# Head of the first layer: four column tiles for its second matmul, early stack copies, x loaded by SP, and a spectral mix in two halves

## The chip, the cores and the metric

The kernel runs on one core of a Trainium2 chip. The metric is device time in microseconds (us), lower is better. TensorE (PE) multiplies matrices into PSUM; VectorE (DVE), ScalarE (ACT) and GpSimd (POOL) work elementwise; SyncE (SP) issues DMAs. POOL issues DMAs too. Each engine runs its own program in order and waits on semaphores, so whatever stands behind a waiting instruction waits as well.

## The reference

Two layers, each `x = x + f(groupnorm(x))`, on x of shape (8, 8, 256, 256). Only the first layer is touched here. In short:

```python
h = gconv1x1(concat(x_grouped, grid), fc0)        # 4 groups, 2+2 -> 10 channels each
for i in range(4):
    xf = rfft2(h)                                 # only 24 x 12 modes are kept
    h1 = irfft2(einsum('bgixy,gioxy->bgoxy', xf_modes, w_spectral[i]))
    h  = h1 + gconv1x1(h, w[i])
    if i < 3: h = gswish(h, beta[i])
h = gswish(gconv1x1(h, fc1), beta[3])             # 10 -> 128 per group
return gconv1x1(h, fc2)                           # 128 -> 2 per group
```

The second layer is a state-space scan over 4096 tokens per image (a Mamba block); it takes the time from about 8790 us to the end of the span.

## The kernel before

`fno_stage` runs the first layer in a hardware loop over the 8 batch elements. All activations of one element lie in the tile `h`, 80 partitions (4 groups x 2 image halves x 10 channels) by 32768 pixels. A batch has these parts, and every engine's program passes through them in the same order.

*fc0.* SP loads x in chunks, VectorE normalizes them, TensorE multiplies, ScalarE writes `h`.

*Four spectral layers* (`pe_layer`, `act_layer`, and the loops over l on VectorE and POOL). TensorE transposes `h` in blocks and applies the column transform (`transposes`, `columns`, L263 to L287); VectorE and ScalarE copy the transposes out (L434), ScalarE collects the columns in F1 (L439), VectorE transposes F1 (L638). TensorE makes the kept modes (L302); ScalarE copies them, scaled, to `fr` (L458); VectorE negates the imaginary part (L642) and mixes the channels: four products (L649) and two sums (L652) over the whole `tmp`, then `osn` (L665, L666) and one `o_ready`. TensorE transforms back in y (L316, L318), one of ten output channels after another, with `i_ready` for every two; ScalarE (groups 0 and 1, L462, L463) and VectorE (groups 2 and 3, L676, L677) copy the rows into the lowest part of `rowW`. The other 96 rows of `rowW` hold copies of the pointwise weights: rows 30 to 127 by POOL in one copy behind `g_ready` (L519), rows 0 to 29 by VectorE (L672). Then TensorE multiplies `rowW` by `h` (L330) in 32 pairs of blocks and ScalarE writes `h` back (L472; in the last layer L469).

*The final part* (fc1, fc2, residual). It goes in 16 units of 2048 pixels, 4 blocks of 512 each. fc1 is done in bf16 pieces: VectorE splits a unit of `h` into three pieces in four steps (`split_step`), and SP copies them into one of two `stack` tiles in 24 DMAs (`move`, L246: 12 of piece 0, 8 of piece 1, 4 of piece 2). A step is one group of one block. TensorE's order is

```python
fc1(kk + (i + 2) // STEPS, (i + 2) % STEPS)   # L412: two steps ahead; at a unit's start it waits for the stack
if i % 2:
    fc2(kk, i)                                # L414: steps i - 1 and i
```

ScalarE applies Silu to each step (L507) and fc2 gives a PSUM bank with partitions 32g + 2i + half. VectorE adds bias and x in place in `xr` (`residual`, L711), in the order

```python
split_step(u + 1, 0); split_step(u + 1, 1)
residual(u, 0)
split_step(u + 1, 2); split_step(u + 1, 3)
residual(u, 1); residual(u, 2); residual(u, 3)
```

and `split_step(u, 0)` waits until all copies of unit u-1 have landed. POOL loads x into the two halves of `xr` (L532, 1024 pixels each, 4 DMAs) and stores the result (L539); a load waits for the store of the same half. `tmp`, `rowW`, the stacks and `xr` share the tile `scratch`. SP ends the batch by waiting for the stores.

## Time and profile before

| | |
|---|---|
| timed runs | 22674.31 to 22681.35 us, median 22679.94 (3 runs) |
| profiled execution | 22642.88 us, its span 22641.3 us |
| busy in the span | PE 69%, DVE 70%, ACT 57%, POOL 64% |
| first layer, mean per batch | about 1093 us, 8 batches |
| mean granted TensorE clock | 0.776 |

A timeline row gives the start from the span's beginning, the duration (of merged instructions together), the engine (SPq is SP's queue of DMA issues), the line in the kernel, the operation, what is written and read, and how many were merged. What stands in brackets is the idle time of the engine before it, and what ended it. A window row gives the length of a stretch and each engine's busy time in it, then the granted clock, the DMA engines' share and GB/s.

### The profile page before, as it was taken

The page shows a single profiled execution, that of the slowest core. Times are in us where ns is not written, and L with a number is a line of the kernel's source. Part 1 is how long each engine was busy: PE and PEld are TensorE (multiplying, and loading weights), DVE is VectorE, ACT ScalarE, POOL GpSimd, SP SyncE. Part 2 cuts the span into 40 slices and gives each one's busy share as a digit, 9 for nine tenths or more (in the row PEclk, how much of TensorE's full clock was granted, in tenths as well). Part 3 has the DMA queues.
Part 4 walks back from the last instruction along what each step waited for, and adds up shares of the span by engine and source line. Part 5 has one row for each costly group of instructions (what it writes and reads, how often), then busy time and mean ns, then how long its engine had stood idle before and what let it go on. Part 6 is the DMA issues. An engine that isn't in the chain of part 4 may idle for free.

```text
span 22641.3 us, 307594 instructions
## 1 busy us (share of the span) xinstructions
PE 15719.2 (69%) x79038; PEld 5359.2 (24%) x79038; DVE 15823.6 (70%) x13701; ACT 12827.4 (57%) x17451; POOL 14506.1 (64%) x7792
## 2 busy tenths in 40 slices
PE   6878777778777776666666666666666666666666
PEld 4242425152424241111111111111111111111111
DVE  3333323333333333999999999999999999999999
ACT  4646455555555554555555555555555555655655
POOL 0202020202020112999999999999999999999999
PEclk8988888889888887776767777767767767777667
DMA  0203030302021213545544554545555544554544
GB/s 23 64 21 69 16 71 14 76 15 70 20 67 24 61 29 99 165 165 164 165 165 163 166 165 164 166 165 163 166 165 163 167 164 163 167 165 162 167 165 156
DMA packets 838844, 2651.22 MB, mean 117 GB/s; under 512 B 172441, under 2 KB 208545, under 8 KB 828833
## 3 DMA queue, kind: packets, MB, share of 16 engines
q1 hardware_dynamic: 771488, 2599.19, 36.6%
q0 software_dynamic: 65536, 33.78, 0.8%
q14 instruction: 1412, 11.56, 0.2%
q8 instruction: 408, 6.68, 0.1%
HBM read 2296.23 MB, written 50.59 MB: 104 GB/s over the span
## 4 chain that ended last, share of the span: by engine, by line
DVE 22%; issue 20%; POOL 11%; ACT 4%; DVEq 2%; PE 1%; POOLq 0%; DMA 0%; SPq 0%; ACTq 0%
DVE hs L1581 16%; POOL hc L1530 7%; DVE drive L1570 6%; POOL drive L1539 3%; ACT PSM L1327 1%; ACT L1327 1%; POOL dtx L1549 1%; PE PSM L1161 1%; DVEq L1580 1%; PE PSM L1178 0%; ACT L1435 0%; DVE ta L1604 0%; DVEq L1578 0%; ACT L1406 0%; ACT wm L1438 0%
## 5 line engine op out<-in xcount | busy, mean ns | idle before, releaser
L1581 DVE TENSOR_TENSOR_SCAN hs<-PSM,carry,drive 128x512 f32<-128x512 f32 x8208 | 9921.7, 1262 | 577.1 <-ACT PSM L1327 388.0
L1530 POOL TENSOR_TENSOR hc<-hs,cb 128x1024 f32<-128x1024 f32 x4104 | 9579.3, 2364 | 454.7 <-DVE hs L1581 424.5
L1161 PE MATMUL PSM<-hc,ident_m 64*64 64x512 f32 x32808 | 6411.6, 867 | 4574.4 <-POOL hc L1530 4552.8
L1327 ACT ACTIVATE PSM<-dt_,a_neg 128x512 f32<-128x512 f32 x8208 | 5563.8, 687 | 4039.1 <-DVE hs L1581 3966.9
L1539 POOL TENSOR_TENSOR drive<-dtx,bb 128x1024 f32<-128x1024 f32 x1539 | 3639.0, 2365 | 0.0
L1161 PEld LDWEIGHTS PSM<-hc,ident_m 64*64 64x64 f32 x32808 | 1222.3, 170 | 9323.0 <-issue 9314.6
L1570 DVE TENSOR_TENSOR drive<-PSM,bb 128x1024 f32<-128x1024 f32 x2565 | 3064.8, 1199 | 311.3 <-ACT PSM L1339 253.4
L519 POOL COPY scratch<-wcur 96x7840 f32<-96x7840 f32 x32 | 215.0, 6719 | 4186.2 <-DVE Gs L638 4186.2
L507 ACT ACTIVATE Gs<-PSF,b1sp,sp_f 128x1024 f32<-128x1024 f32 x1536 | 1793.1, 1201 | 1279.7 <-PE PSF L383 1279.4
L398 PE MATMUL PSF<-Gs,wmix 128*32 128x512 f32 x6144 | 2068.0, 620 | 1.0
L711 DVE SCALAR_TENSOR_TENSOR scratch<-PSF,b_s,scratch 128x512 f32<-128x512 f32 x512 | 384.4, 751 | 2200.8 <-PE PSF L398 2200.8
L330 PE MATMUL PSF<-h,scratch 128*80 128x256 f32 x8192 | 1823.3, 386 | 106.5 <-DVE scratch L677 106.5
L434 DVE COPY scratch<-PSF 128x640 f32<-128x640 f32 x512 | 422.1, 824 | 1917.3 <-PE PSF L272 1917.3
L539 POOL DMA_DIRECT2D x_dram<-scratch x1024 | 540.1, 532 | 1705.5 <-DVE scratch L711 1559.3
L532 POOL DMA_DIRECT2D scratch<-in_x_dram x1024 | 553.1, 542 | 1587.6 <-DMA x_dram<-scratch 775.0
L383 PE MATMUL PSF<-scratch,w_s 120*128 120x512 bf16 x4096 | 1144.9, 405 | 573.2 <-DMA scratch<-h 372.6
L330 PEld LDWEIGHTS PSF<-h,scratch 128*80 128x80 f32 x8192 | 1250.7, 153 | 680.4 <-DVE scratch L677 121.9
L472 ACT ACTIVATE h<-PSF,spb,sp_r 80x1024 f32<-80x1024 f32 x768 | 918.4, 1200 | 371.8 <-PE PSF L330 371.3
L398 PE MATMUL PSF<-z_last,wmix 128*32 128x512 f32 x2048 | 1078.9, 653 | 0.0
L1333 ACT COPY carry<-hs 128x4 f32<-128x4 f32 x2051 | 399.7, 195 | 773.3 <-DVE hs L1581 762.0
L383 PEld LDWEIGHTS PSF<-scratch,w_s 120*128 120x128 bf16 x4096 | 326.8, 100 | 1746.7 <-issue 1499.4
L362 PE MATMUL PSF<-scratch,w_s 128*80 128x512 f32 x1024 | 512.3, 664 | 293.3 <-DVE scratch L631 293.3
(183 smaller groups left out, 14125.9 us busy)
## 6 DMA issues: line engine op xcount, KB each, us to landing
bb<-bc_dram SPq DMA_DIRECT2D x2052, 512.0 KB, 4.9
cb<-bc_dram SPq DMA_DIRECT2D x2052, 512.0 KB, 4.1
scratch<-wmix SPq DMA_DIRECT2D x2560, 80.0 KB
wmix<-in_wsp_dram SPq DMA_DIRECT2D x32, 1200.0 KB, 5.4
scratch<-h SPq DMA_DIRECT2D x480, 80.0 KB
shuf<-x_dram SPq DMA_DIRECT2D x528, 32.0 KB
u<-shuf SPq DMA_DIRECT2D x260, 64.0 KB, 2.9
bc_dram<-bcs SPq DMA_DIRECT2D x65, 256.0 KB, 4.2
```

The costliest lines, as they stand in the source:

```text
L330: m = nc.tensor.matmul(PS[0:CH, PAIR[k % 3] + (yy // 2) % 2, (yy % 2) * H:(yy % 2 + 1) * H], rowW[:, yy, :], h[:, H * yy:H * (yy + 1)], st ...
L383: m = nc.tensor.matmul(bank([0, 4][i % 2] + yh), w1_s[0:STACK, 2 * g + yh, :], stack[i // (STEPS // 2)][0:STACK, g, blk * BLOCK:(blk + 1) ...
L398: m = nc.tensor.matmul(PS[QUAD * g:QUAD * (g + 1), 6 + blk % 2, :], w2_s[:, 2 * g + yh, :], z[s % ZBUF][:, yh * BLOCK:(yh + 1) * BLOCK], s ...
L472: nc.scalar.activation(out, bank(PAIR[k % 3], 2)[0:CH, :], ACT.Silu, scale=sp_r[0:CH, bass.ds(l, 1)], bias=spb[0:CH, bass.ds(l, 1)]).then_ ...
L507: nc.scalar.activation(z[i % ZBUF], bank([0, 4][i % 2], 2), ACT.Silu, scale=sp_f[:, g:g + 1], bias=b1sp[:, g:g + 1]).then_inc(z_act, 1)
L532: pool.dma_start(xr[c % 2][QUAD * g:QUAD * g + 4, :], x_half[b, 4 * g:4 * g + 4, c * RCHUNK:(c + 1) * RCHUNK]).then_inc(xr_in[c % 2], 16)
L1161: m = nc.tensor.matmul(PS[cols, YB + a, :], ident_m[rows, rows], hc[rows, q % 4, dh, :], start=False, stop=False, skip_group_check=True, t ...
L1327: nc.scalar.activation(decay(q, dh), dt_[:, dh, :], ACT.Exp, scale=a_neg[:, q % PAIRS, 2 * (q // PAIRS) + dh:2 * (q // PAIRS) + dh + 1]).t ...
L1530: nc.gpsimd.tensor_tensor(hc[:, q % 4, :, :], hs[:, q % 4, :, :], row_of(cb, q), ALU.mult).then_inc(hc_done, 1)
L1539: nc.gpsimd.tensor_tensor(drive[:, q % 4, :, :], dtx[:, :, :], row_of(bb, q), ALU.mult).then_inc(px_done, 1)
L1570: v.tensor_tensor(drive[:, q % 4, :, :], dtx_p, row_of(bb, q), ALU.mult).then_inc(bx_done, 1)
L1581: v.tensor_tensor_scan(hs[:, q % 4, dh, :], decay(q, dh), drive[:, q % 4, dh, :], carry[:, q, dh:dh + 1], ALU.mult, ALU.add).then_inc(scan ...
```

## The change

- fc2: the two image halves of a group no longer accumulate in one column tile. Each goes to a column tile of its own, four for a pair of steps, with two PSUM banks for a block (6 and 7, or 2 and 3). `residual` therefore takes two instructions for a block, and `xr` holds 512 pixels of 2 x 2 channels in 2 partitions of each tile.
- x is loaded by SP, not by POOL: 64 chunks of 512 pixels a batch, four DMAs each, placed between and behind the copies of the stack. POOL keeps the stores, now also one for each 512 pixels.
- The first unit's copies start as soon as layer 4 has read the rows of `rowW` on which the first stack lies (13 pairs of 32).
- The mix: ScalarE writes `fr` with the input channel innermost, and its negated part too; `tmp` moves from `scratch` to `Gs`; VectorE mixes output channels 0 to 5 and then 6 to 9 with an `o_ready` for each; POOL makes all weight rows of `rowW` in three copies (rows 96 to 127 at the layer's start, 0 to 63 behind the last columns, 64 to 95 behind the transpose); of the 20 row copies ScalarE takes 12, VectorE 8.

```diff
-RCHUNK = 1024
+RCHUNK = 512
@@ SP, final part
+                def load(c):
+                    if c >= 2:
+                        sp.wait_ge(x1_out[c % 2], (b * (NRC // 2) + c // 2) * (G * 16))
+                        stand(sp)
+                    for q in range(2):
+                        for s in range(2):
+                            lo = QUAD * (2 * q + s)
+                            sp.dma_start(xr[c % 2][lo:lo + SC, :, :],
+                                         x_quad[b, q, s][:, :, c * RCHUNK:(c + 1) * RCHUNK]).then_inc(xr_in[c % 2], 16)
...
+                sp.wait_ge(h_written, START + (b + 1) * HPB - NPAIR + FREE[0])
+                stand(sp)
                 for piece in range(3):
                     move(0, piece)
+                sp.wait_ge(h_written, START + (b + 1) * HPB)
+                stand(sp)
+                load(0)
+                load(1)
                 for u in range(1, NUNIT):
                     if u >= 2:
                         sp.wait_ge(z_mm, b * (PIX // BLOCK * G) + (u - 1) * (UNIT // BLOCK * G))
                         stand(sp)
-                    for piece in range(3):
-                        move(u, piece)
...
+                    move(u, 0)
+                    load(4 * (u - 1) + 2)
+                    move(u, 1)
+                    move(u, 2)
+                    for c in range(3, 6):
+                        load(4 * (u - 1) + c)
+                load(NRC - 2)
+                load(NRC - 1)
@@ TensorE
-            pe.wait_ge(o_ready, START + n + 1)
-            stand(pe)
             for o in range(WID):
+                for half, (lo, hi) in enumerate(OHALF):
+                    if o == lo:
+                        pe.wait_ge(o_ready, START + 2 * n + half + 1)
+                        stand(pe)
...
-                    for yh in range(2):
-                        for s in (i - 1, i):
-                            g = s % G
-                            m = nc.tensor.matmul(PS[QUAD * g:QUAD * (g + 1), 6 + blk % 2, :],
+                    for q, s in enumerate((i - 1, i)):
+                        g = s % G
+                        for yh in range(2):
+                            lo = QUAD * (2 * q + yh)
+                            m = nc.tensor.matmul(PS[lo:lo + QUAD, OBANK[blk % 2] + g // 2, :],
                                                  w2_s[:, 2 * g + yh, :],
                                                  z[s % ZBUF][:, yh * BLOCK:(yh + 1) * BLOCK],
-                                                 start=(yh == 0), stop=(yh == 1),
-                                                 skip_group_check=True, tile_position=(0, QUAD * g))
...
+                                                 start=True, stop=True,
+                                                 skip_group_check=True, tile_position=(0, lo))
+                        m.then_inc(z_used, 1)
@@ ScalarE
+            for part, of, inv in [(0, 0, inv_q), (1, 1, inv_q), (2, 1, inv_n)]:
+                m = nc.scalar.activation(fr[:, part, :, :].rearrange("p k i -> p i k"), fv[:, of, :, :], ACT.Copy,
+                                         scale=inv[:, bass.ds(l, 1)])
@@ POOL
                     pool.wait_ge(w_cur, n + 1)
+                    stand(pool)
+                    replicate(F1ROWS, HALF)
+                    pool.wait_ge(x_ready, (n + 1) * NYB)
+                    stand(pool)
+                    replicate(0, HTROWS)
                     pool.wait_ge(g_ready, n + 1)
                     stand(pool)
...
+                    replicate(HTROWS, F1ROWS).then_inc(w_rep, 1)
@@ VectorE
-                    v.tensor_scalar(fr[:, 2, :, :], fr[:, 1, :, :], -1.0, None, ALU.mult).then_inc(mixv, 1)
...
+                    for half, (lo, hi) in enumerate(OHALF):
+                        done = mv0 + 6 * half
+                        product(0, 0, 0, lo, hi)
+                        product(1, 1, 2, lo, hi).then_inc(mixv, 1)
+                        v.wait_ge(mixv, done + 1)
+                        gather(0, lo, hi).then_inc(mixv, 1)
...
+                    v.wait_ge(xr_in[k % 2], ((b * NUNIT + u) * 2 + k // 2 + 1) * (G * 16))
                     v.wait_ge(z_used, ZBUF + G * (b * NBLK + u * (UNIT // BLOCK) + (k + 1)))
...
+                    for a in range(2):
+                        blk = xr[k % 2][:, a, :]
+                        m = v.scalar_tensor_tensor(blk, bank(OBANK[k % 2] + a), b2_s[:, a:a + 1], blk, ALU.add, ALU.add)
+                    m.then_inc(x1_done, 1)
```

## Rows read from the trace of the kernel before

**Rows 1.** Busy time by stretch, one batch: fc0 and layers, then the final part.
```profile
59.00:675.60 616.60, 469.61 (x3588) 307.50 (x3588) 208.46 (x172) 301.69 (x315) 26.88 (x4) 0.88 0.06 16
675.60:1152.20 476.60, 387.43 (x1536) 91.38 (x1536) 151.99 (x125) 295.55 (x257) 136.71 (x256) 0.90 0.36 80
```
**Rows 2.** Costliest groups of the page: ScalarE's activation behind fc1.
```profile
L507 ACT ACTIVATE Gs<-PSF,b1sp,sp_f 128x1024 f32<-128x1024 f32 x1536 | 1793.1, 1201 | 1279.7 <-PE PSF L383 1279.4
```
**Rows 3.** Timeline of SP's queue: the stack copies of one unit, the next unit's start.
```profile
894.76 15.36 SPq L246 DMA_DIRECT2D scratch<-wmix  x20
910.24 2.97 SPq L246 DMA_DIRECT2D scratch<-h  x4
922.00 15.73 SPq L246 DMA_DIRECT2D scratch<-wmix  x20
```
**Rows 4.** Timeline of all engines at that unit boundary.
```profile
905.41 2.09 POOL L539 DMA_DIRECT2D x_dram<-scratch  x4 [3.56 <-DVE scratch L711]
...
911.25 2.28 POOL L532 DMA_DIRECT2D scratch<-in_x_dram  x4 [3.75 <-DMA x_dram<-scratch]
...
915.40 1.89 PE L383 MATMUL PSF<-scratch,w_s 120*128 120x512 bf16 x4 [3.08 <-DMA scratch<-h]
...
917.22 1.06 PE L398 MATMUL PSF<-Gs,wmix 128*32 128x512 f32 x1
...
919.98 0.75 DVE L711 SCALAR_TENSOR_TENSOR scratch<-PSF,b_s,scratch 128x512 f32<-128x512 f32 x1 [9.64 <-PE PSF L398]
```
**Rows 5.** Timeline: last residuals of unit 0 and of unit 14.
```profile
727.24 0.75 DVE L711 SCALAR_TENSOR_TENSOR scratch<-PSF,b_s,scratch 128x512 f32<-128x512 f32 x1 [4.87 <-PE PSF L398]
...
1114.38 0.75 DVE L711 SCALAR_TENSOR_TENSOR scratch<-PSF,b_s,scratch 128x512 f32<-128x512 f32 x1 [7.52 <-PE PSF L398]
```
**Rows 6.** Timeline: a batch's last store, SP's restart, x loads; a load in batch 2.
```profile
1136.08 0.75 DVE L711 SCALAR_TENSOR_TENSOR scratch<-PSF,b_s,scratch 128x512 f32<-128x512 f32 x1 [4.09 <-PE PSF L398]
1137.48 2.06 POOL L539 DMA_DIRECT2D x_dram<-scratch  x4 [5.40 <-DVE scratch L711]
1144.32 0.36 SPq L214 DMA_DIRECT2D scratch<-in_x_dram  x1
...
1157.56 0.29 SPq L221 DMA_DIRECT2D scratch<-in_x_dram  x1
...
1158.38 0.25 SPq L221 DMA_DIRECT2D scratch<-in_x_dram  x1
...
2215.13 2.28 POOL L532 DMA_DIRECT2D scratch<-in_x_dram  x4 [2.41 <-DMA x_dram<-scratch]
```
**Rows 7.** Timeline: layer 4's last 20 pairs on TensorE, first fc1 of the final part.
```profile
639.66 34.70 PE L330 MATMUL PSF<-h,scratch 128*80 128x256 f32 x160
...
699.65 1.89 PE L383 MATMUL PSF<-scratch,w_s 120*128 120x512 bf16 x4 [25.29 <-DMA scratch<-z_last]
```
**Rows 8.** Timeline of the mix in one layer of batch 2.
```profile
1295.97 6.72 POOL L519 COPY scratch<-wcur 96x7840 f32<-96x7840 f32 x1 [156.44 <-DVE Gs L638]
...
1300.25 2.51 DVE L642 TENSOR_SCALAR Gs<-Gs 128x120 f32<-128x120 f32 x1 [4.45 <-ACT Gs L458]
1302.89 4.41 DVE L649 TENSOR_TENSOR scratch<-wmix,Gs 128x1200 f32<-128x1200 f32 x2
1307.33 2.65 DVE L652 TENSOR_REDUCE oc<-scratch 128x120 f32<-128x2400 f32 x1
...
1317.70 1.10 PE L316 MATMUL PSF<-invy_s,oc 24*32 24x256 f32 x8 [18.32 <-DVEq L668]
...
1321.44 1.01 ACT L462 COPY scratch<-PSF 32x512 f32<-32x512 f32 x1 [21.22 <-PE PSF L318]
...
1331.94 13.28 PE L330 MATMUL PSF<-h,scratch 128*80 128x256 f32 x53 [3.45 <-DVE scratch L677]
```
**Rows 9.** One line's instructions, all layers: duration in ns, min, median, max.
```profile
L642 DVE TENSOR_SCALAR Gs<-Gs x32: 2506/2957/4095, 200.9 to 8236.5; 128x120 f32<-128x120 f32 x32
```
**Rows 10.** Timeline of the setup: a contiguous operation on two tensors.
```profile
37.24 1.22 DVE L597 TENSOR_TENSOR scratch<-scratch 128x1024 f32<-128x1024 f32 x1
```

More of the change, by code:

```diff
@@ L4 @@
 import numpy as np
+import math
 F32 = mybir.dt.float32
@@ L190, in fno_stage @@
         AHEAD = 2
+        FREE = [math.ceil(math.ceil((q + 1) * G * UNIT / 2 / CH) / 4) for q in range(2)]
         block = ctx.enter_context(nc.Block())
@@ L254, in _ @@
                         stand(sp)
-                    for piece in range(3):
-                        move(u, piece)
-                sp.wait_ge(x1_out, (b + 1) * (NRC * G * 16))
-                stand(sp)
-            sp.wait_ge(x1_out, NB * NRC * G * 16)
+                    move(u, 0)
[6 more added lines that the diff above has]
+                load(NRC - 1)
+                for q in range(2):
+                    sp.wait_ge(x1_out[q], (b + 1) * (NRC // 2 * G * 16))
+                    stand(sp)
+            for q in range(2):
+                sp.wait_ge(x1_out[q], NB * NRC // 2 * G * 16)
         def pe_layer(pe, n, hbase):
```

139 lines of the change are left out of this document (61 added, 78 removed).

## The prediction

> **What bounds the kernel now.** I read the table of stretches first, then the costliest groups, then the timeline of one unit boundary on every engine, and last the mix of one layer. The first layer runs 8 times, once for each batch element, at about 1093 us each; the scan stage behind it is untouched. In a batch, 616.6 us are the fc0 product and four spectral layers, and 476.6 us are the final part [rows 1]. In that part ScalarE is busy 62%, VectorE 32%, and TensorE 81%, which looks like a TensorE bound.
>
> The boundaries say otherwise. A unit of 2048 pixels needs 24 stack copies on SP's queue: 894.76 to 913.21, so 18.45 us [rows 3]. They land and TensorE starts at 915.40, 2.19 us behind the last issue. TensorE runs four fc1 matmuls of the *new* unit and only then the last fc2 pair of the *old* one (fc1(i+2) stands before fc2(i) in its program), and VectorE's last residual of the old unit starts at 919.98, 4.58 us after the landing [rows 4]. Only behind that residual stands split_step(u+1, 0) on VectorE, and SP's next copies start at 922.00, 2.02 us after the residual [rows 3, 4]. The ring is 18.45 + 2.19 + 4.58 + 2.02 = 27.24 us. The last residuals of unit 0 and unit 14 start at 727.24 and 1114.38, 27.65 us per unit [rows 5]. So the final part is bound by one ring through SP, TensorE, VectorE and back to SP, and TensorE's work fits in it with a stall (3.08 us, ended by a DMA, at 915.40 [rows 4]).
>
> **The loads of x on SP: the term that decides.** Behind move(u, 2) SP now issues load(4u-1), load(4u) and load(4u+1). The last waits until chunk 4u-1 has been stored, since it takes the same half of xr. Chunk 4u-1 is the last block of unit u-1: its residual is the very one that follows the landing of stack u. So SP, which before was free to issue unit u+1's copies as soon as split_step(u+1, 0) was done, now stands at this load; queued behind it are all 24 copies of the next unit, and everybody waits for those. Take t = 0 at the start of that residual.
> - Two scalar_tensor_tensor of 0.75 us instead of one: 1.42 us (each starts some 0.67 us after the one before).
> - VectorE's end to POOL's first issue: 1137.48 - 1136.08 - 0.75 = 0.65 us; four issues, 2.09 us [rows 4, 6].
> - Landing, seen by the waiting engine. Between store and load on POOL stand 3.75 us under copy traffic (911.25 [rows 4]) and 2.41 us in a quiet stretch (2215.13 [rows 6]); SP itself restarted 4.78 us after a batch's last store (1139.54 to 1144.32 [rows 6]), which holds its loop's end. There are no copies in flight here, so I take 2.4; bounds 2.0 and 4.8.
> - Four loads. Two x loads with a grid load between start 0.82 us apart [rows 6], 0.45 us each: 1.8 us. Bounds 0.29 and 0.77 each (a stack copy: 15.36 us for 20 [rows 3]), so 1.2 to 3.1 us.
>
> SP's first copy thus starts at 1.42 + 0.65 + 2.09 + 2.4 + 1.8 + 0.1 = 8.4 us against 2.02: **+6.4** per unit. load(4u-2), which stands between move(u, 0) and move(u, 1), finds its store landed (residual at about 5.5, stored by 12; SP gets there at 17.6), but its issues are in the ring: **+1.8**. The other two loads lie in the wait for the store and cost nothing.
>
> **Four column tiles for fc2.** A pair of steps now puts four matmuls on four column groups, instead of two times two. On the trace two tiles run side by side: eight records in four slots, two of 0.85 us (TensorE at half clock after its stall) and two of 0.42 us (from 917.22 [rows 4]; the next slots start at 918.07, 918.88 and 919.30). Four tiles leave two slots: 0.85 us or so less in a slow pair, 0.85 in a fast one. In the ring stands one pair: **-0.9**. All other pairs have the ring's slack for cover, now larger than before; ScalarE's 16 activations of 1.20 us [rows 2] are at most 19.2 us in a unit, against a ring of 34. If four do not run side by side, -0.9 becomes 0.
>
> Unit, together: +6.4 + 1.8 - 0.9 = **+7.3 us**, ring 27.24 to 34.5. From unit 0's last residual to unit 14's there are 14 rings in a batch, 112 in all: 112 x 7.3 = **+818 us**. Bounds: store and loads at their low ends give +6.4 - 0.4 - 0.6 and +1.2 - 0.9, so +5.7, say +5.3 if the four loads start while the store's last part lands; at their high ends +6.4 + 2.4 + 1.3 and +3.1 - 0.9, so +12.3. Hence +594 to +1378.
>
> A rule speaks against this step's size. The Trainium skill, "DMA: Bandwidth & Descriptors", section "Issuing engines are not separate DMA queues", says that the issuing engine saves only sequencer time, "usually small relative to the DMA itself"; with nothing else moved, the loads' new home would be worth near nothing. It becomes the first rival below. The trace's rows show the other side: what matters is what is queued behind a wait.
>
> **First pieces early.** Layer 4's last activation ends at 675.6 (the cut in [rows 1]), and TensorE started fc1 at 699.65 after 25.29 us of waiting for the copies [rows 7]. Now SP starts them once 13 of 32 pairs are written, 19 pairs of 34.70/20 = 1.735 us [rows 7] before the end, 33 us for 18.45 + 2.2: all hidden by the layer. fc1 starts at once. But unit 1's copies go out only after the layer's end (its stack lies on rows still read) and after 8 loads: 3.8 us, then 9.2 us of move(1, 0), then load(2), which here does wait: block 0's residual comes 6 to 7 us after the layer's end, its store has landed at about 14.4; loads 1.8, copies 9.2, landing 2.2, last fc2 3.7. The last residual of unit 0 starts at 675.6 + 31.3, against 727.24 (+51.6): -20.3 us a batch, **-162 us** (bounds -190 and -130). The 24 us that fc1 gains are not all kept, as the ring, not fc1, sets the next step.
>
> **Tail.** From unit 14's last residual the last loads go store by store: load(61) issued by 8.4, residual(15, 1) at 10.4, load(63) landed at 20.8, then residual, store and SP's restart by 29.7. Before it was 1144.32 - 1114.38 = 29.9 [rows 5, 6]. No change.
>
> **The mix.** Today the two fr copies are followed by a negation on VectorE that takes 2.96 us in the median for 120 elements [rows 9]. Its end, 1302.76 [rows 8], is 0.07 us after POOL's 6.72 us copy ends (1302.69), and so in the other layers I looked at: the negation waits for POOL's copy. In the new kernel a third ScalarE copy (0.31 us) takes its place, and POOL's copy is cut in three, 2.2 us early in the layer, 4.4 us behind the last column matmul and 2.2 us behind the transpose (6.72/7840 per element), over before fr is there. Products start 2.96 + 0.13 - 0.31 = 2.8 us earlier.
> VectorE's products and sums took 2 x 4.41 + 2 x 2.65 = 14.1 us, then osn, and only then TensorE began (1317.70) [rows 8]. Now 6 of 10 channels: 8.5 us + 0.6 for osn and the doubled fixed costs = 9.1, or 7.4 if the products speed up. TensorE starts 6.5 to 9 us earlier still than the 2.8 explain; the second half, 5.0 to 6.3 us, is done before TensorE has finished the first (about 6.8 us). But the row copies are the next limit: 20 copies of 1.01 us, ten on each engine from 1321.44 to 1331.8, and TensorE's next phase waited for them (1331.94) [rows 8]. Now VectorE is late, so ScalarE takes 12: first i_ready about 1312, 12.3 us, end about 1324.5 (1326.2 with slow products), where VectorE's 8 are over too. Against 1331.94 that is 5.8 to 7.4 us less; I take **6.5 per layer**, 32 layers, **-208 us**. Bounds: 4 (VectorE's transposed copies held up by POOL's early piece, 2.2 us) and 8.2: -128 to -262.
>
> How fast the products get: a contiguous subtraction of 1024 elements took 1.22 us [rows 10], so 1200 would be 1.43 where the row has 2.2. The new fr layout makes that operand contiguous, where it had a step of 12 elements. The Trainium skill, "SBUF — State Buffer", on 16-byte cachelines, says that each access that crosses to a new line pays; by that rule the row is explained and the products fall to 1.43 each, 7.4 us a layer; by the row alone, 5.8.
>
> **Sum.** +818 - 162 - 208 = +448 us on the profiled execution's 22642.9 us (span 22641.3), 23091 us. The timed runs' median, 22679.94, is 37 us higher; I carry the difference over: 23128 us. Low ends together: +594 - 190 - 262 = +142; high ends: +1378 - 130 - 128 = +1120.
>
> **Rivals.**
> 1. *The load's wait is covered, faster.* If load(4u+1) finds its store landed when SP reaches it, the ring changes by +1.8 - 0.9 = +0.9: 112 x 0.9 - 162 - 208 = -269, 22411 us. For it: before, POOL's loads never stopped the ring. Against: in TensorE's order the residual comes 5.8 us after the last copy is issued, and SP can issue two loads in 3.6; the store ends 6.5 us later still. It needs the last fc2 pair to run before the stack has landed; then the wait is under 2 us. Chance 0.08.
> 2. *TensorE is the bound and the four tiles pay, faster.* A unit of 8 pairs would fall from 22.5 us to ScalarE's 19.2 and the ring with it: at least 3.3 x 120 = 396, with 162 and 208 together -766, 21914 us. For it: 81% busy. Against: the stall at every boundary and 18.45 us of issues [rows 3, 4]. Chance 0.03.
> 3. *The ring and the gains cancel.* Ring +3.3 (a store seen in under 2 us and loads issued in 0.3): 370 - 370 = 0, 22680 us; no row is that quick. Chance 0.03 within 0.2%, the bound below which a run of this kernel can't tell a change.
> 4. *SP restarts slowly.* SP sees the store only after the 4.78 us of the batch's end, not after 2.4: +9.7 a ring, 112 x 9.7 - 370 = +716, 23396 us. For it: it is the only row in which SP waits for a store. Against: it ends a loop as well. Chance 0.12.
>
> My forecast has the rest, 0.74. Slower: 0.86; within 0.2%: 0.03; faster: 0.11. The range is 22860 (near the low sum, 22822) to 23520: it holds rival 4 and leaves out the sum of all high ends, 23800, which asks for four dear terms at once.
>
> **What would show it.** In the changed profile SP's first copies of a unit start some 8.4 us after the old unit's last residual, not 2; last residuals of successive units lie 34 to 35 us apart; the final part grows from 476.6 to about 560 us while TensorE's share in it falls; SP's waits name the store; fc2 records show two slots for a pair; fc1 starts within 1 us of the layer's end; the negation is gone, and the phase from transpose to L330 shrinks from 39 to about 32.5 us. I am wrong if unit starts are 28 us apart or less, or if the loads issue right behind the copies.

## The result, and the profile after

The changed kernel takes **23224.49 us** (median of 4 runs, 23221.74 to 23231.85), the kernel before 22677.12 us in 4 runs (22661.34 to 22681.35). The ratio is 1.0243, 95% interval 1.0225 to 1.0261: 547 us slower, where +448 was forecast (23128 us, range 22860 to 23520). The profiled execution took 23221.74 us, with a span of 23220.1 us and a mean granted TensorE clock of 0.760 (before: 0.776).

The first thing to read is where the 579 us between the two spans lie. SP's first load of the second layer marks the boundary. One line's instructions give it (first and last start behind the durations); this is the kernel before,

```profile
L1052 SPq DMA_DIRECT2D hs<-x_dram x8: 332/333/348, 8807.2 to 8898.8; - x8
```

and this the same line in the changed kernel:

```profile
L1084 SPq DMA_DIRECT2D hs<-x_dram x8: 332/333/343, 9163.3 to 9256.1; - x8
```

The first layer grew by 356.1 us. What lies behind it, whose code the change does not touch, grew from 13834.1 to 14056.8 us: **+222.7**.

**Final part.** Busy time by stretch of the changed kernel, one batch, fc0 with the layers and then the final part (they answer to [rows 1]):

```profile
58.70:642.00 583.30, 467.80 (x3588) 305.77 (x3588) 177.45 (x190) 311.06 (x327) 36.17 (x12) 0.92 0.07 20
642.00:1194.00 552.00, 302.40 (x1536) 55.62 (x1536) 187.29 (x186) 290.83 (x258) 143.49 (x256) 0.77 0.28 65
```

In this batch the layers became 33.3 us shorter and the final part 75.4 us longer. TensorE's share in the latter fell from 81% to 55%, and its granted clock from 0.90 to 0.77. Its busy time fell too, by 85 us: fc2 now runs in half as many slots. For the rest of the longer stretch it waited.

SP's queue over one unit of the changed kernel (answers to [rows 3]):

```profile
853.74 9.39 SPq L264 DMA_DIRECT2D scratch<-wmix  x12
863.49 1.53 SPq L253 DMA_DIRECT2D scratch<-in_x_dram  x4
865.13 6.02 SPq L264 DMA_DIRECT2D scratch<-wmix  x8
871.27 2.97 SPq L264 DMA_DIRECT2D scratch<-h  x4
874.52 13.36 SPq L253 DMA_DIRECT2D scratch<-in_x_dram  x12
888.12 9.02 SPq L264 DMA_DIRECT2D scratch<-wmix  x12
```

The three loads behind the copies hold the queue for 13.36 us, although four of their DMAs take 1.53 us. A narrower window of the same queue shows the last four alone:

```profile
886.38 1.50 SPq L253 DMA_DIRECT2D scratch<-in_x_dram  x4
```

Timeline of the other engines around the same boundary (answers to [rows 4]; two consecutive last residuals):

```profile
845.44 1.41 DVE L743 SCALAR_TENSOR_TENSOR scratch<-PSF,b_s,scratch 128x512 f32<-128x512 f32 x2 [12.10 <-PE PSF L433]
...
876.05 1.89 PE L417 MATMUL PSF<-scratch,w_s 120*128 120x512 bf16 x4 [14.48 <-DMA scratch<-h]
...
877.86 1.07 PE L433 MATMUL PSF<-Gs,wmix 128*32 128x512 f32 x2
877.87 1.07 PE L433 MATMUL PSF<-z_last,wmix 128*32 128x512 f32 x2
878.72 1.07 PE L433 MATMUL PSF<-Gs,wmix 128*32 128x512 f32 x2
...
879.89 1.41 DVE L743 SCALAR_TENSOR_TENSOR scratch<-PSF,b_s,scratch 128x512 f32<-128x512 f32 x2 [12.08 <-PE PSF L433]
...
882.16 2.65 POOL L577 DMA_DIRECT2D x_dram<-scratch  x4 [10.83 <-DVE scratch L743]
```

The ring can be walked through in these rows: residual at 879.89; store from 882.16 to 884.81; SP's load(4u+1) at 886.38; the next unit's copies at 888.12, **8.23 us** behind the residual (before: 2.02). The previous time round, the last copy of the stack ended at 874.24, TensorE started at 876.05 and the residual stood at 879.89. From one last residual to the next: 34.45 us. Four fc2 matmuls (two and two) start together at 877.86 and 877.87, and the next four from 878.72: four column tiles run side by side, in two slots. SP's waits over the whole span (total us, times, longest) put a sum on the queue's wait for stores:

```profile
SPq L206 <- DMA x_dram<-scratch: 1154.1, 164, 12.1
```

In the kernel before, SP waited for stores at the batches' ends alone, 8 times and 267.2 us in all.

**Mix.** Timeline of one layer's mix in the changed kernel (answers to [rows 8]):

```profile
193.62 2.85 DVE L673 STREAM_TRANSPOSE Gs<-scratch 128x2560 f32<-128x2560 f32 x1 [2.90 <-ACT scratch L473]
...
196.61 2.30 PE L334 MATMUL PSF<-Gs,dfty_s 128*32 128x120 f32 x64 [3.79 <-DVE Gs L673]
...
199.63 0.46 ACT L492 ACTIVATE Gs<-PSF,inv_n 128x120 f32<-128x120 f32 x1
200.22 1.73 DVE L681 TENSOR_TENSOR Gs<-wmix,Gs 128x720 f32<-128x720 f32 x2 [3.76 <-ACT Gs L492]
...
207.63 1.10 PE L350 MATMUL PSF<-invy_s,oc 24*32 24x256 f32 x8 [8.73 <-DVEq L704]
...
211.36 12.11 ACT L498 COPY scratch<-PSF 32x512 f32<-32x512 f32 x12 [11.27 <-PE PSF L352]
...
215.01 8.28 DVE L709 COPY scratch<-PSF 32x512 f32<-32x512 f32 x8 [2.26 <-PE PSF L352]
...
223.60 16.69 PE L364 MATMUL PSF<-h,scratch 128*80 128x256 f32 x65 [5.18 <-ACT scratch L498]
```

In the kernel before, the transpose and TensorE's product behind it stand ahead of [rows 8]:

```profile
1292.96 2.85 DVE L638 STREAM_TRANSPOSE Gs<-scratch 128x2560 f32<-128x2560 f32 x1 [2.90 <-ACT scratch L439]
...
1295.95 3.43 PE L302 MATMUL PSF<-Gs,dfty_s 128*32 128x120 f32 x64 [3.79 <-DVE Gs L638]
```

From the transpose to L364 it is 30.0 us, where it was 39.0 (1292.96 to 1331.94); the means over all 32 layers are 30.4 and 39.5. VectorE's products start 0.13 us behind the last ScalarE copy; the negation is gone.

### The profile page after: what moved, and what is told of

Same layout as the page of the kernel before. It is cut to its first block, busy times and chain, and to the rows that moved or that the text cites. A ratio compares the mean times of both kernels' runs of the same rounds, so it can differ in the third digit from the quotient of the medians.

```text
span 23220.1 us, 316586 instructions
## 1 busy us (share of the span) xinstructions
PE 15033.6 (65%) x79038; PEld 5063.0 (22%) x79038; DVE 15851.3 (68%) x14342; ACT 12868.1 (55%) x17547; POOL 14641.5 (63%) x7856
## 4 chain that ended last, share of the span: by engine, by line
issue 21%; DVE 20%; POOL 12%; ACT 4%; DVEq 2%; PE 1%; POOLq 0%; DMA 0%; ACTq 0%; SPq 0%
DVE hs L1613 14%; POOL hc L1562 8%; DVE drive L1602 5%; POOL drive L1571 3%; ACT PSM L1359 1%; ACT L1359 1%; PE PSM L1210 1%; POOL dtx L1581 1%; PE PSM L1193 1%; DVEq L1612 0%; ACT L1467 0%; DVE ta L1636 0%; ACT L1438 0%; DVEq L1610 0%; ACT wm L1470 0%
## 5 line engine op out<-in xcount | busy, mean ns | idle before, releaser
L577 POOL DMA_DIRECT2D x_dram<-scratch x2048 | 1148.8, 561 | 3827.4 <-DVE scratch L743 3446.5
L1602 DVE TENSOR_TENSOR drive<-PSM,bb 128x1024 f32<-128x1024 f32 x2565 | 3065.1, 1199 | 524.8 <-issue 268.6
L553 POOL COPY scratch<-wcur 96x2560 f32<-96x2560 f32 (+1 forms) x96 | 289.3, 3032 | 3883.4 <-ACT wcur L480 3063.6
L743 DVE SCALAR_TENSOR_TENSOR scratch<-PSF,b_s,scratch 128x512 f32<-128x512 f32 x1024 | 719.7, 744 | 2797.1 <-PE PSF L433 1612.3
L417 PE MATMUL PSF<-scratch,w_s 120*128 120x512 bf16 x4096 | 1330.7, 422 | 1843.9 <-DMA scratch<-h 1698.1
L364 PE MATMUL PSF<-h,scratch 128*80 128x256 f32 x8192 | 1849.9, 390 | 160.4 <-DVE scratch L709 129.2
L364 PEld LDWEIGHTS PSF<-h,scratch 128*80 128x80 f32 x8192 | 1265.2, 155 | 746.3 <-DVE scratch L709 175.7
L433 PE MATMUL PSF<-Gs,wmix 128*32 128x512 f32 x6144 | 1191.4, 643 | 6.4 <-ACT z_last L543 5.9
L417 PEld LDWEIGHTS PSF<-scratch,w_s 120*128 120x128 bf16 x4096 | 274.5, 103 | 3299.9 <-issue 1922.7
L304 PE MATMUL PSF<-ident_s,h 80*128 80x80 f32 x8192 | 642.8, 236 | 43.4 <-ACT h L508 33.4
L433 PE MATMUL PSF<-z_last,wmix 128*32 128x512 f32 x2048 | 639.6, 708 | 0.0
```

Of the source, the lines that this page charges most:

```text
L364: m = nc.tensor.matmul(PS[0:CH, PAIR[k % 3] + (yy // 2) % 2, (yy % 2) * H:(yy % 2 + 1) * H], rowW[:, yy, :], h[:, H * yy:H * (yy + 1)], st ...
L417: m = nc.tensor.matmul(bank([0, 4][i % 2] + yh), w1_s[0:STACK, 2 * g + yh, :], stack[i // (STEPS // 2)][0:STACK, g, blk * BLOCK:(blk + 1) ...
L433: m = nc.tensor.matmul(PS[lo:lo + QUAD, OBANK[blk % 2] + g // 2, :], w2_s[:, 2 * g + yh, :], z[s % ZBUF][:, yh * BLOCK:(yh + 1) * BLOCK], ...
L577: pool.dma_start(x1_quad[b, q, s][:, :, c * RCHUNK:(c + 1) * RCHUNK], xr[c % 2][lo:lo + SC, :, :]).then_inc(x1_out[c % 2], 16)
L1602: v.tensor_tensor(drive[:, q % 4, :, :], dtx_p, row_of(bb, q), ALU.mult).then_inc(bx_done, 1)
```

## The experiments

All ratios are to the kernel before, timed beside each kernel on the same chip (its median there was between 22651.83 and 22677.12 us), with 95% intervals. The first-layer length is the start of SP's first load of the second layer in that kernel's trace; the rest of the span is the second layer. The last column is the place of the first instruction of the scan's innermost hardware loop in VectorE's program. Only its differences carry the argument: when every VectorE instruction of the built program is counted, each place is 64 higher.

| kernel | median us | ratio [95%] | first layer | second layer | loop head |
|---|---|---|---|---|---|
| before | 22677.12 | 1 | 8807.2 | 13834.1 | 247 |
| after | 23224.49 | 1.0243 [1.0225, 1.0261] | 9163.3 | 14056.8 | 263 |
| e1_late_load | 22783.36 | 1.0060 [1.0043, 1.0077] | 8727.5 | 14037.4 | 263 |
| e2_pad_after | 23027.88 | 1.0167 [1.0150, 1.0184] | 9183.0 | 13847.1 | 503 |
| e3_pad_before | 22861.85 | 1.0096 [1.0079, 1.0113] | 8801.4 | 14051.3 | 263 |
| e4_no_mix | 23365.53 | 1.0317 [1.0299, 1.0334] | 9429.4 | 13938.1 | 257 |
| e5_pool_loads | 23139.05 | 1.0213 [1.0196, 1.0230] | 9074.1 | 14064.9 | 263 |
| e6_mix_only | 22433.96 | 0.9901 [0.9884, 0.9917] | 8578.9 | 13871.6 | 253 |
| e7_early_only | 22451.26 | 0.9910 [0.9893, 0.9926] | 8604.6 | 13843.5 | 247 |
| e8_mix_early | 22239.37 | 0.9816 [0.9800, 0.9832] | 8362.9 | 13871.2 | 253 |
| e9_order_before | 22315.01 | 0.9845 [0.9828, 0.9861] | 8472.1 | 13842.3 | 247 |
| e10_order_after | 22955.01 | 1.0129 [1.0112, 1.0146] | 8900.5 | 14050.1 | 263 |
| e11_best | 21906.25 | 0.9663 [0.9647, 0.9679] | 8028.3 | 13873.5 | 253 |
| e12_late_order | 22570.79 | 0.9962 [0.9948, 0.9976] | 8525.2 | 14051.0 | 263 |

### The load in front of the next unit's copies

**e1_late_load** is the changed kernel with load(4u+1) moved behind the first piece of the next unit's copies:

```diff
                     move(u, 0)
+                    if u >= 2:
+                        load(4 * (u - 1) + 1)
                     load(4 * (u - 1) + 2)
                     move(u, 1)
                     move(u, 2)
-                    for c in range(3, 6):
+                    for c in range(3, 5):
                         load(4 * (u - 1) + c)
+                load(NRC - 3)
                 load(NRC - 2)
                 load(NRC - 1)
```

> The changed kernel, with only load(4u+1) moved: SP issues it behind move(u+1, 0), where its store has long landed, instead of behind move(u, 2). Ring theory (SP stands at that load and the next unit's 24 copies queue behind it): the start of a unit's first copies goes back to 2 to 3 us after the old unit's last residual, the ring falls from 34.25 us to about 30.2 (2.0 + 0.7 + 9.2 + 8 loads of 0.39 + 9.2 + 2.2 + 3.7), 112 x 4.0 = 454 us less than the changed kernel, some 22770 us. Rival (the copies are slower because loads of x share the DMA engines with them, not because of the wait): the same loads are issued, so the ring stays near 34 us and the time near 23224.

Measured: 22783.36 us, 441 below the changed kernel; the first layer is 435.8 us shorter. SP's queue in its trace:

```profile
799.43 9.02 SPq L264 DMA_DIRECT2D scratch<-wmix  x12
808.73 3.36 SPq L253 DMA_DIRECT2D scratch<-in_x_dram  x8
812.21 6.02 SPq L264 DMA_DIRECT2D scratch<-wmix  x8
818.35 2.97 SPq L264 DMA_DIRECT2D scratch<-h  x4
821.60 3.18 SPq L253 DMA_DIRECT2D scratch<-in_x_dram  x8
829.57 6.02 SPq L264 DMA_DIRECT2D scratch<-wmix  x8
```

The same sixteen DMAs of x are issued per unit, and none holds the queue any longer: eight take 3.36 and 3.18 us. The unit is 30.14 us (799.43 to 829.57) instead of 34.4. So the stop at load(4u+1) is shown to be the larger part of what the final part lost. What is left is about 2.5 us a unit over [rows 5] (2.9 in the mean of all batches, 30.28 against 27.41). The issues of the eight loads that now lie between the copies, some 3.3 us, are of that size; no run took them out alone.

**e5_pool_loads** is the changed kernel with the loads back on POOL, load(c+2) behind store(c), still in chunks of 512 pixels:

```diff
                 for c in range(NRC):
                     store(c)
+                    if c + 2 < NRC:
+                        load(c + 2)
```

> The changed kernel with the loads of x back on POOL: behind store(c) POOL issues load(c+2), in chunks of 512 pixels, and SP's queue holds the stack copies alone. Ring theory: SP goes on 2.7 us after the last residual (2.02 and the second residual instruction), 18.4 of copies, 2.2, 3.7: a ring of 27.0 us, 112 x 7.25 = 812 us less in the first layer, 22410. Rival (POOL becomes the bound, since it waits for each store before the next load: 2.1 + 2.4 to 3.75 + 2.1 to 2.3 us a chunk, 6.6 to 8.2, 26 to 33 us a unit): a ring near 30 us, some 22750, with POOL's idle time ended by its own stores. The second layer keeps the changed kernel's loss in either case, as VectorE's inner loop starts at instruction 263.

Measured: 23139.05 us, far from the 22410 of the first theory and well above the rival's 22750 too. Waits between 715 and 1080 us of its trace (total, times, longest):

```profile
DVE scratch L739 <- DMA scratch<-in_x_dram: 225.8, 45, 9.4
...
POOL scratch L560 <- DMA x_dram<-scratch: 114.7, 42, 3.6
```

and POOL's timeline:

```profile
767.07 0.56 POOL L560 DMA_DIRECT2D scratch<-in_x_dram  x1 [2.15 <-DMA x_dram<-scratch]
767.78 1.91 POOL L560 DMA_DIRECT2D scratch<-in_x_dram  x3 [0.15 <-issue]
769.95 2.42 POOL L569 DMA_DIRECT2D x_dram<-scratch  x4 [0.26 <-issue]
774.50 0.56 POOL L560 DMA_DIRECT2D scratch<-in_x_dram  x1 [2.12 <-DMA x_dram<-scratch]
```

One chunk is a chain of load, store, and a wait for the store, 7.43 us here (767.07 to 774.50) and up to 9 in busier places. Before, a unit had two such chains; in chunks of 512 it has four, and they make a ring of their own: the last residuals lie 33.0 us apart in the mean. With chunks of this size the loads cost almost as much on POOL as on SP (the first layer is 89 us shorter here than in the changed kernel); with the old chunks of 1024 pixels on POOL, e8_mix_early below, it is 800 us shorter. (That kernel also leaves out the four column tiles; chunk size and tiles were not tried apart.)

### The second layer

**e3_pad_before** is the kernel before with 16 one-column memsets on VectorE, once, ahead of the second layer:

```diff
             v.memset(cenp[:, :], 0.0)
+            for i in range(16):
+                v.memset(spare[:, i:i + 1], 0.0)
```

> The kernel before, plus 16 such memsets on VectorE ahead of the second layer, so that its inner loop starts at instruction 263, as in the changed kernel. Placement theory: the first layer stays, the second takes some 223 us more with 4.8 us at each back edge: 22900 us. Rival (the second layer's loss comes from the first layer's changed data flow or clock): 22680 us.

**e2_pad_after** is the changed kernel with 240 such memsets in the same place:

```diff
             v.memset(cenp[:, :], 0.0)
+            for i in range(240):
+                v.memset(spare[:, i:i + 1], 0.0)
```

> The changed kernel, plus 240 memsets of one column each on VectorE, once, ahead of the second layer, into a tile that nothing reads. In the traces the second layer, whose code is the same, takes 223 us more in the changed kernel (14065 against 13842 us), and VectorE idles 4.76 us instead of 1.23 at its inner loop's back edge. Placement theory: it depends on where VectorE's inner loop lies in its program; the head is instruction 247 in the kernel before and 263 in the changed one, 503 here, which is 247 + 256. The second layer goes back to about 13842 us, the back edge to some 1.2 us, and the whole to about 23020 (240 memsets cost 15 us or less). The Trainium skill (Advanced Engine Details and Errata, ISA Cache) states cache lines of 256 instructions, which is why the shift is brought to 256. Rival (data in memory left otherwise by the first layer, or a clock that carries over): no change of the second layer, 23235 us.

Measured: the 16 memsets, which run once, made the kernel before **slower by 0.96%**, and its second layer 14051.3 us long, 5.5 us from the changed kernel's. The 240 memsets made the changed kernel **faster** by some 197 us and its second layer 13847.1 us, 13 from the old. VectorE's waits in the scan, with no releaser in the profile. Kernel before:

```profile
DVE drive L1570 <- issue: 23.9, 16, 2.0
```

After:

```profile
DVE drive L1602 <- issue: 268.6, 55, 7.0
```

e3_pad_before:

```profile
DVE drive L1571 <- issue: 267.4, 55, 6.2
```

e2_pad_after:

```profile
DVE drive L1603 <- issue: 38.0, 27, 2.5
```

The wait stands where the loop's last instruction is followed by its first one. Timeline of VectorE in the kernel before, at the first such place,

```profile
9432.91 2.45 DVE L1581 TENSOR_TENSOR_SCAN hs<-PSM,carry,drive 128x512 f32<-128x512 f32 x2
9436.59 2.36 DVE L1570 TENSOR_TENSOR drive<-PSM,bb 128x1024 f32<-128x1024 f32 x2 [1.23 <-issue]
```

and in the changed one:

```profile
9795.57 2.45 DVE L1613 TENSOR_TENSOR_SCAN hs<-PSM,carry,drive 128x512 f32<-128x512 f32 x2
9802.78 2.36 DVE L1602 TENSOR_TENSOR drive<-PSM,bb 128x1024 f32<-128x1024 f32 x2 [4.76 <-issue]
```

The scan's work is the same: over the second layer VectorE was busy 12856.12 us before and 12855.44 after, at a granted clock of 0.71 in both. So the added 222.7 us are shown to come, but for 6 to 13 us, from how many instructions stand in VectorE's program ahead of the loop, and not from what the first layer does to the data, the DMAs or the clock. The table's last two columns give the whole series: 247 13834 to 13844 us, 253 13871 to 13874, 257 13938, 263 14037 to 14065, 503 13847. The changed kernel has 16 more instructions in VectorE's program (the mix twice, and residuals in two pieces), and so moved the head from 247 to 263.

The traces also show where VectorE stands. In the changed kernel it jumps back, runs the loop's first two instructions, which only set registers and wait for semaphores, until 9798.62, and starts the third 4.08 us later:

```profile
L1601 DVEq ALU_OP  x2: 40/40/40, 9802.7 to 9802.9; - x2
```

No semaphore ends this stop, but a packet of instructions is fetched in it (queues between 9798.7 and 9802.7):

```profile
q14 instruction: 1, 0.01, 0.5%
```

In 48 of the 56 jumps back the third instruction comes over 2 us behind the second, and in each of the 48 such a packet starts inside the stop, mostly 1.7 to 1.8 us before its end; in e3_pad_before it is 48 of 56 and 48 of 48 again. In the kernel before and in e2_pad_after no stop of 2 us stands in this place.

The stop has not gone there, it lies later in the loop. In the medians over the jumps back, the instruction that comes late is the third with the head at 263, the ninth at 257 (e4_no_mix), the thirteenth at 253 (e6_mix_only) and the nineteenth at 247: each time the same place in the program, 265. It starts 4.3 to 4.4 us behind the loop's first instruction in all four. What differs is the work that VectorE has been given by then: none at 263, two products at 257, and products and scans at 253 and 247, which cover most of the stop. In e2_pad_after, at 503, it is the nineteenth again.

The waits without a releaser move with the stop, from the product to the scan. In e4_no_mix,

```profile
DVE hs L1598 <- issue: 44.6, 32, 2.5
```

where the kernel before has 2.0 us in 11 times at its scan. So the price falls step by step with the distance from the head to this place (217, 104, 37 us), and with 256 more instructions ahead the stop stands where it did at 247.

The Trainium skill, "Advanced Engine Details and Errata", section "ISA Cache", says that instructions are cached in lines of 256, two of them on engines other than TensorE. The fixed place, its return after 256 and the packet in each stop agree with a border between two such lines. The loop is 540 instructions long. Which engine asked for a packet is not shown, and no shift other than these was tried. One plain reading is contradicted, that more lines are fetched: the profile page's queue of instruction packets has in the kernel before

```profile
q14 instruction: 1412, 11.56, 0.2%
```

and in e3_pad_before, which is 217 us slower in the second layer, 1411. As much is fetched; what differs is how much work covers the wait for it.

### The other parts, one by one

**e4_no_mix** is the changed kernel with the old mix. Cut to its core:

```diff
-        fr = zflat[:, 0:3 * WID * KY].rearrange("p (a k i) -> p a k i", a=3, k=KY)
+        fr = zflat[:, 0:3 * WID * KY].rearrange("p (a i k) -> p a i k", a=3, i=WID)
...
-                for half, (lo, hi) in enumerate(OHALF):
-                    if o == lo:
-                        pe.wait_ge(o_ready, START + 2 * n + half + 1)
-                        stand(pe)
+            pe.wait_ge(o_ready, START + n + 1)
+            stand(pe)
```

> The changed final part (four column tiles, early copies, loads on SP) with the mix, the rows' copies and POOL's weight copies as before; VectorE's inner loop of the second layer is then at instruction 247 as before. Ring theory with placement: the layers keep their 8.4 us each more than the changed kernel (+269), the second layer loses its extra 223, the final part is that of the changed kernel (+75 a batch against before, +604): about 23280 us. Rival for the layers (the gain of the layers comes from the final part's clock or early copies, not from the mix): layers as in the changed kernel, about 23010.

Measured: 23365.53 us. The first layer is 9429.4 us, 266.1 more than with the new mix, 8.3 us per layer. The second layer is 13938.1: the expectation puts the loop head at 247, but counted in the built program it stands at 257, since the residual's second instructions and their waits stay. The 104 us that this costs are more than the miss of 85.

**e6_mix_only** is the kernel before with the new mix, **e7_early_only** the kernel before with the first copies early, **e8_mix_early** both:

```diff
-                sp.wait_ge(h_written, START + (b + 1) * HPB)
...
+                sp.wait_ge(h_written, START + (b + 1) * HPB - NPAIR + 13)
+                stand(sp)
                 for piece in range(3):
                     move(0, piece)
+                sp.wait_ge(h_written, START + (b + 1) * HPB)
+                stand(sp)
```

> The kernel before, with the new mix alone (fr by ScalarE, two halves, tmp in Gs, POOL's three weight copies, 12 and 8 row copies). Theory: the layers give what they give in the changed kernel against the one without the mix, 266 us in all, 8.3 per layer. VectorE's inner loop in the second layer starts at instruction 253; at 247 it cost nothing extra, at 257 some 104 us, at 263 some 215, so 0 to 60 us there. In all 22390 to 22450 against 22650. Rival (the mix only gains beside the new final part): the first layer within 50 us of the kernel before.

> The kernel before, with the first unit's copies started after 13 pairs of layer 4 and nothing else (VectorE's loop stays at 247). Ring theory: fc1 starts with the layer's end, but unit 1's copies go out only then: its stack lands 20.8 us after the layer's end, unit 0's last residual comes at 25.4 instead of 51.6, so 26 us a batch, 210 us in all: 22440. Rival (all 24 us of fc1's head start are lost again, because the rest of the ring catches up): 22650.

> The kernel before with the new mix and the early first copies, without the loads on SP and the four column tiles. If the parts add up: 266 + 210 less in the first layer, 0 to 60 us more in the second (VectorE's loop at 253): 22170 to 22240, faster than either kernel.

Measured: 22433.96, 22451.26 and 22239.37 us; in the first layer the mix -228.3 us, the early copies -202.6, both -444.3 (the sum is -430.9). The two gains are real, add up, and e8_mix_early is 1.84% faster than the kernel before. It also prices the rest by itself: the changed kernel is e8_mix_early with the loads on SP, 512-pixel chunks and four column tiles, and its first layer is 9163.3 - 8362.9 = **+800.4 us** longer.

### TensorE's order

The prediction found that the last fc2 pair of a unit waits for the next unit's stack, only because two fc1 steps stand ahead of it. **e9_order_before** turns this round in the kernel before:

```diff
-                        fc1(kk + (i + 2) // STEPS, (i + 2) % STEPS)
+                        if i % (STEPS // 2) < STEPS // 2 - 2:
+                            fc1(kk, i + 2)
                         if i % 2:
                             fc2(kk, i)
+                        if i % (STEPS // 2) == STEPS // 2 - 1:
+                            for j in (i + 1, i + 2):
+                                fc1(kk + j // STEPS, j % STEPS)
```

> The kernel before, with TensorE's order changed at a unit's end only: the last fc2 pair of a unit now stands ahead of the next unit's first two fc1, not behind them. Ring theory: the last residual no longer waits for the next stack; the ring loses TensorE's 4.58 us and the residual, and is landing 2.2, split 1.3, copies 18.45, 22 us; then TensorE's 22.5 us of work plus a refill of 1 to 2 us set the unit, some 24 us instead of 27.65: 112 x 3.6 = 400 us less, 22250. Rival (the unit's 5 us of stall come from the copies' bandwidth or TensorE's half clock behind a stall, not from what is queued): a ring of 27 us or more, 22650.

Measured: 22315.01 us, 1.55% faster. VectorE's last residuals in its trace:

```profile
749.29 0.75 DVE L718 SCALAR_TENSOR_TENSOR scratch<-PSF,b_s,scratch 128x512 f32<-128x512 f32 x1 [4.09 <-PE PSF L398]
...
773.56 0.75 DVE L718 SCALAR_TENSOR_TENSOR scratch<-PSF,b_s,scratch 128x512 f32<-128x512 f32 x1 [4.09 <-PE PSF L398]
```

A unit takes 24.27 us instead of 27.65. In its SP queue the last copy of this unit's stack ended at 770.13, 3.43 us ahead of the residual, where [rows 3, 4] have 6.77 (913.21 to 919.98): the 3.3 us between them are nearly all of the 3.4 that the unit lost. **e10_order_after** has the same edit in the changed kernel:

> The changed kernel with that same order of TensorE, and the loads where the change put them. Ring theory: chunk 4u-1 is now finished and stored before stack u is complete, so SP finds load(4u+1) ready: landing 1.8 + split 1.3 behind it, against 12 loads of 0.41 that lie in the same time, then 9.2 + 1.6 + 9.1: a ring of 25 to 28 us instead of 34.45, 112 x 6.5 to 9.5 = 730 to 1060 less, 22160 to 22500, with the second layer's 215 us still in it. Rival (the 12 loads themselves are what costs): near 34 us, 23200.

Measured: 22955.01 us, where 22160 to 22500 was expected. This is the run that corrected the theory. SP's queue in its trace:

```profile
766.79 11.06 SPq L253 DMA_DIRECT2D scratch<-in_x_dram  x12
778.10 9.02 SPq L264 DMA_DIRECT2D scratch<-wmix  x12
```

and VectorE's last residual of that unit:

```profile
769.88 1.41 DVE L750 SCALAR_TENSOR_TENSOR scratch<-PSF,b_s,scratch 128x512 f32<-128x512 f32 x2 [9.66 <-DMA scratch<-in_x_dram]
```

The residual no longer waits for TensorE; it waits for its own x. load(4u-1), the first of the twelve DMAs at 766.79, its residual at 769.88, the store (772.14) and load(4u+1) use the same half of `xr`, so they follow one another, and they all lie on SP between two units' copies. With four chunks a unit through two halves, that chain is in the ring whatever TensorE does: the wait for TensorE and the wait for x were two covers over the same stop, and taking one away left the other.

**e12_late_order** has both, the late load and the order:

> The changed kernel with both edits: load(4u+1) behind move(u+1, 0), and the old unit's last fc2 pair ahead of the new unit's first fc1. With the order alone the ring was 32 us (not the 25 to 28 that were expected), because load(4u-1), its residual, its store and load(4u+1), which all use the same half of xr, follow one another between two units' copies: 11.1 us from the first load to the last. Corrected theory: with load(4u+1) out of that place only load(4u-1) is left in the ring, since VectorE's split of the next unit stands behind the residual that needs it: loads 1.5, landing 1.6, residual 1.4, split 1.3, then 9.0 + 3.4 + 9.1 and some 0.6 of gaps, 28 us against 30.4 with the late load alone: 112 x 2.4 = 270 less than that kernel's 22783, some 22500. Rival (nothing but the stack's landing counts once both edits are in): 2 + 1.3 + 21.5, 25 us, 22180.

Measured: 22570.79 us, 0.9962 [0.9948, 0.9976] of the kernel before, 71 above the expectation and not the rival's 22180. A unit is some 28.5 us, and SP's queue nearly fills it: 9.02 + 4.13 + 6.09 + 2.97 + 3.18 = 25.4 us of issues in one unit (26.1 in the one before it). Against e11_best (next), which differs from it only in the loads' home, the chunks and the tiles, the first layer is 497 us longer: 4.3 us for each of 112 units and little else. Even with its stop taken out, SP has more to issue in a unit than it had.

**e11_best** is e8_mix_early with TensorE's new order, and POOL's loads as before:

> The new mix and the early first copies on the kernel before, with TensorE's changed order. If the gains add up (420 of the mix and the early copies, 400 of the order): some 21840 us. If the early copies and the order share a gain at the first unit: up to 30 us more.

Measured: **21906.25 us** (21889.24 to 21909.09), ratio 0.9663 [0.9647, 0.9679] to the kernel before, and 1318 us under the changed kernel. It has the gains of the change and of the order, and leaves out the loads on SP, the small chunks and the four tiles.

## Why the prediction was right in its sign, and where it missed

The first layer was forecast at +448 us and took +356.1. Summed over all eight batches of the two traces (up to ScalarE's last write of `h`; from there to unit 0's last residual; 14 rings; from unit 14's last residual to SP's restart), this is -264.1 for fc0 and the layers, -149.2 for the start, +771.4 for the rings and -2.1 for the tail.

- **The loads of x on SP (+6.4 and +1.8 a unit).** Right, mechanism and place: e1_late_load took 436 us back by moving one load. From the residual to SP's first copy it was 8.23 us against 8.4. Inside, errors cancelled: residual to POOL's first issue 2.27 us (2.07 predicted), four issues 2.65 (2.09), landing seen by SP 1.57 (2.4, below the low bound of 2.0), four loads 1.50 (1.8). The four issues of load(4u-2) took 1.53.
- **Four column tiles (-0.9).** The two slots per pair are there; from the start of TensorE to the residual it is 3.84 us against 4.58 before, -0.74. No run has the tiles alone.
- **The ring's total (+818).** The last residuals of units 0 and 14 of the first batch stand at 674.14 and 1154.04, 34.28 us a unit against 34.5 forecast. In the mean of all batches a unit takes 34.29 us, against 27.41 before: +771, 47 less than forecast. e4_no_mix, which has all this and the old mix, measured +622 in the first layer, and the prediction's sum for it was +656.
- **First pieces early (-162).** Right: the copies go out at 609.41, TensorE starts fc1 at 642.44, 0.4 us behind the layer's end, and unit 0's last residual comes 32.1 us behind that end (31.3 predicted, 51.6 before); -149 over all batches. By itself the part is worth more (e7_early_only, -202.6). In the changed kernel eight loads (3.62 us of issues), a wait of 2.8 us at load(2) and its issues (1.52) lie in the same stretch; how much each takes was not tried.
- **Tail (0).** SP restarts 32.0 us after unit 14's last residual in the first batch (29.9 before), but earlier than before in the later ones: -2 in all.
- **The mix (-208).** Mechanism right, size too small in the changed kernel: -264 by the sum, -266 against e4_no_mix, 2 to 4 us beyond its bound. In the kernel before it is -228 (e6_mix_only), inside the bounds. In the layer shown, TensorE starts 14.0 us behind the transpose (24.7 before), and the phase is 9.0 us shorter where it took 6.5. Two terms were mis-sized. ScalarE's first row copy starts 17.7 us behind the transpose, where the prediction had 19.0. Most of this is TensorE's product behind the transpose: 2.30 us here against 3.43 in the layer of [rows 8] (it took 1.85 to 3.43 in either kernel). Before, this made no difference, as VectorE's negation ended only with POOL's copy: TensorE's next start stood 24.7 us behind the transpose in all 32 layers. With that wait gone, a faster product shortens the phase. The other is the middle taken between slow and fast products (5.8 and 7.4), where they came out fast. The costliest groups of the changed kernel, by shape:

```profile
L681 DVE TENSOR_TENSOR Gs<-wmix,Gs 128x720 f32<-128x720 f32 x128 | 110.5, 905 | 122.8 <-ACT Gs L492 121.7
L681 DVE TENSOR_TENSOR Gs<-wmix,Gs 128x480 f32<-128x480 f32 x128 | 78.5, 655 | 6.0 <-DVE osn L702 4.7
```

905 and 655 ns are 1.56 us for 1200 elements, where one took 2.2 with the old layout. The rule of the Trainium skill, "SBUF — State Buffer", on 16-byte cachelines, by which they would fall, agrees with this trace; the price worked out for it had been 1.43. `tmp` went to another tile in the same change, and the two were not tried apart.
- **"The scan stage behind it is untouched" (0).** This is the step that failed. Its code is untouched, but its place in VectorE's program is not, and that cost +222.7 us. The forecast's other errors go the other way (-47 in the rings, +13 at the start, -2 in the tail, -56 in the layers, together -92). A further -34 come from the 37 us between a profiled run and the median, which were carried over: in the changed kernel they were 3. That the total is only 96 us off is therefore luck; without the scan's part the forecast would have been too high by 126.
- **The rivals.** 1 (the wait is covered) and 3 (it cancels) are out by the 8.23 us; 2 (TensorE is the bound) by its share of 55%; 4 (SP restarts slowly) by the landing of 1.57 us: at the end of a batch SP again restarted 4.84 us after the last store (1181.22 to 1186.06), so the 4.78 us of [rows 6] belong to that place and not to a wait for a store. For the rule on issuing engines (the Trainium skill, "DMA: Bandwidth & Descriptors", section "Issuing engines are not separate DMA queues"), the runs show its limit: the issues themselves are small (1.5 us for four), and the wait queued ahead of the copies was worth 436 us in all.

## What to carry to other kernels

Before a DMA is moved to another engine's queue, ask for its wait, not its cost: a load that reuses a buffer brings the wait for the store, and everything behind it in that queue waits as well. A buffer of two halves passed four times a unit makes a chain of load, use, store, load, which enters any ring that it shares a queue with; half-size chunks give it twice as many links. And when a time moves in a stretch whose code and work are the same, compare the waits without a releaser where a loop jumps back, and test with a few idle instructions ahead of the loop before looking for a cause in the data.

## What the runs showed that was not expected

The place of a hardware loop in an engine's program has a price of its own, set by how much work stands between the loop's first instruction and the next place at which the engine must wait for instructions. On VectorE, 16 instructions that run once cost 217 us of a 13.8 ms scan (head at 247 against 263), 10 cost 104 (257), 6 cost 37 (253), and 256 cost 13 (503). Where the loop jumps back, the waits without a releaser at the first product are 16 with 23.9 us in all in the one place, and 55 with 268.6 in the other. The price is large enough to hide a gain or to pose as one: e12_late_order beats the kernel before by 0.38%, and with its loop in the old place it would have been some 1.3% (an estimate from the 217 us). That holds for the comparisons here too, so the edits of the first layer are best read in the first layer's column.
